# Local attention with two buffers for the gathered neighbourhoods instead of one

## What was changed

`windows` gets two halves, used by pairs of even and odd number. The gather of pair i waits for the reduction of pair i - 2 instead of that of pair i - 1, and each half has its own semaphore for landed gathers. VectorE's loop over the pairs, which was a loop on the device, is written out four times, because the half and the semaphore depend on i. The order of the issues on the queue, the sizes of the transfers and the work of the engines stay as they were.

```diff
-        windows = m.sb("windows", [P, 2 * NT, WIN * C])
+        windows = m.sb("windows", [P, 2, 2 * NT, WIN * C])
...
-        weights_in, frames_in, windows_in = m.sem("weights_in"), m.sem("frames_in"), m.sem("windows_in")
+        weights_in, frames_in = m.sem("weights_in"), m.sem("frames_in")
+        windows_in = m.sem("windows_in_even"), m.sem("windows_in_odd")
...
-                if i:
-                    sp.wait_ge(windows_used, i)
+                if i >= 2:
+                    sp.wait_ge(windows_used, i - 1)
                 for j in range(2):
                     src = x[2 * i + j]
                     src = bass.AP(src.tensor, src.offset, [[C, P], [P * C, NT], [1, WIN * C]])
-                    sp.dma_start(windows[:, NT * j:NT * j + NT, :], src).then_inc(windows_in, 16)
+                    sp.dma_start(windows[:, i % 2, NT * j:NT * j + NT, :], src).then_inc(windows_in[i % 2], 16)
...
-            with dve.Fori(0, PAIRS) as i:
+            for i in range(PAIRS):
...
-                dve.wait_ge(windows_in, i * 32 + 32)
-                rows = windows[:].rearrange("p t (s c) -> p (t s) c", c=C)
+                dve.wait_ge(windows_in[i % 2], (i // 2) * 32 + 32)
+                rows = windows[:, i % 2].rearrange("p t (s c) -> p (t s) c", c=C)
                 link(dve.tensor_tensor(rows, rows, soft[:].rearrange("p t s -> p (t s)").unsqueeze(2)
                                        .to_broadcast([P, 2 * NT * WIN, C]), ALU.mult))
                 dve.tensor_reduce(H[:, bass.ds(i * 2 * NT, 2 * NT), :],
-                                  windows[:].rearrange("p t (s c) -> p t c s", c=C), AX_X,
+                                  windows[:, i % 2].rearrange("p t (s c) -> p t c s", c=C), AX_X,
                                   ALU.add).then_inc(windows_used, 1)
```

## The program it belongs to

```python
N_B, L_IN, C, WIN = 8, 750, 64, 9          # batch, frames, channels, window
W = L_IN - WIN + 1                         # 742 positions
qry = x[:, 4:4 + W] @ W_qry                # the window's middle frame
key = x @ W_key
score[b, w, s] = v . tanh(qry[b, w] + key[b, w + s] + bias)     # s = 0 .. 8
p = softmax(score, axis=s)
H[b, w] = sum over s of p[b, w, s] * x[b, w + s]
```

## The kernel as it stood

| | before |
|---|---|
| time, median of 3 runs | 22554.7 us (22538.8 to 22566.53) |
| span of the profiled execution | 22538.0 us |
| busy: PE / PEld / DVE / ACT / POOL | 66% / 32% / 63% / 47% / 30% |
| DMA packets of the whole span | 450.03 MB, mean 20 GB/s |
| neighbourhood gathers (`tok_windows`) | 8 issues of 1669.5 KB |
| frame loads (`tok_frames`) | 8 issues of 187.5 KB |

### One profiled run, no edit

How to read it: one execution, slowest core, us unless ns; L and a number is a source line. 1 busy time by engine, 2 the same in 40 slices (tenths; PEclk the granted TensorE clock), 3 DMA queues, 4 the chain that set the end, 5 groups by cost and what they waited for, 6 DMA issues and landing times. The chain is left out here.

```text
span 22538.0 us, 368907 instructions
## 1 busy us (share of the span) xinstructions
PE 14834.0 (66%) x130417; PEld 7100.4 (32%) x130417; DVE 14098.6 (63%) x30345; ACT 10613.0 (47%) x13992; POOL 6833.0 (30%) x6158
## 2 busy tenths in 40 slices
PE   5999999999999999999977882222222222232313
PEld 3333333333333333333344551122111212121212
DVE  4776767767677776767745555555555555555554
ACT  2887878878787887878832441000000000000000
POOL 0000000000000000000000005777777777777776
PEclk6999999999999999999967885555555555555555
DMA  0000000000000000000000001111111111111111
GB/s 28 2 2 2 2 2 2 2 2 2 2 2 2 2 2 2 2 2 2 2 2 3 1 1 34 47 46 47 47 46 47 47 46 47 46 47 46 47 46 41
DMA packets 224104, 450.03 MB, mean 20 GB/s; under 512 B 116794, under 2 KB 117506, under 8 KB 221876
## 3 DMA queue, kind: packets, MB, share of 16 engines
q0 software_dynamic: 196608, 403.05, 6.8%
q1 hardware_dynamic: 25372, 19.88, 0.3%
HBM read 419.49 MB, written 1.52 MB: 19 GB/s over the span
## 5 line engine op out<-in xcount | busy, mean ns | idle before, releaser
L694 ACT ACTIVATE l_diff_a<-l_keys,l_qcol 128x742 f32 (+1 forms) x10752 | 8812.9, 904 | 842.3 <-PE l_p_dist L406 776.8
L578 DVE TENSOR_SCALAR l_diff_v<-l_keys,l_qcol 128x742 f32 (+1 forms) x12992 | 7129.2, 603 | 2566.8 <-PE l_p_dist L406 2506.2
L406 PE MATMUL l_p_dist<-l_diff_a,l_sel 128*32 128x371 f32 x43008 | 8547.6, 479 | 256.1 <-ACT l_diff_a L694 128.9
L406 PE MATMUL l_p_dist<-l_diff_v,l_sel 128*32 128x371 f32 x51968 | 8052.1, 479 | 0.0
L1375 POOL DMA_INDIRECT mem_got<-in_L_ffn_table_dram,mem_rows x6144 | 6817.9, 1110 | 1998.1 <-issue 1948.5
L406 PEld LDWEIGHTS l_p_dist<-l_diff_a,l_sel 128*32 128x32 f32 x43008 | 2550.7, 109 | 4264.5 <-issue 2969.3
L817 POOL IOTA moe_ids_int<- 106x56 int32 x1 | 0.2, 192 | 11451.3 <-POOLq L291 11451.3
L1423 PE MATMUL mem_p_t<-ident,mem_probs 128*128 128x128 f32 x1344 | 370.8, 421 | 3958.9 <-ACT mem_probs L1705 3956.8
L1597 DVE TENSOR_TENSOR mem_got<-mem_got,mem_share 128x2048 f32<-128x2048 f32 x384 | 881.4, 2295 | 3073.7 <-DMA mem_got<-in_L_ffn_table_dram,mem_rows 3058.5
L406 PEld LDWEIGHTS l_p_dist<-l_diff_v,l_sel 128*32 128x32 f32 x51968 | 2417.5, 110 | 29.6 <-issue 29.6
L1705 ACT ACTIVATE mem_probs<-mem_p_s,mem_top 128x128 f32<-128x128 f32 (+5 forms) x384 | 243.5, 634 | 4422.9 <-DVE mem_top L1607 4422.9
(11 more groups left out here) (379 smaller groups left out, 13834.0 us busy)
## 6 DMA issues: line engine op xcount, KB each, us to landing
mem_got<-in_L_ffn_table_dram,mem_rows POOLq DMA_INDIRECT x6144, 2.5
tok_windows<-in_x_dram SPq DMA_DIRECT2D x8, 1669.5 KB
tok_frames<-in_x_dram SPq DMA_DIRECT2D x8, 187.5 KB
out_dram<-H SPq DMA_DIRECT2D x1, 1484.0 KB
den_before<-den_xn SPq DMA_DIRECT2D x1, 1470.0 KB
moe_w<-in_L_ffn_W_dram SPq DMA_DIRECT2D x2, 256.0 KB
l_wqv_in<-in_L_attn_wqv_w_dram SPq DMA_DIRECT2D x1, 384.0 KB
mem_keys_in<-in_L_ffn_pk_keys_dram SPq DMA_DIRECT2D x1, 128.0 KB, 2.6
```

What stands on the lines that cost most here:

```text
L406: last = pe.matmul(p_dist[32 * g:32 * g + 32, base + half * BANK:base + half * BANK + HALF], weights, tile[:, half * HALF:(half + 1) * HAL ...
L578: dve.tensor_scalar(diff_v[:, n % V_RING, :], keys[:, h, :], qcol[:, h, pair:pair + 1], 0.0, ALU.subtract, ALU.max).then_inc(s["tiles_v"], 1)
L694: act.activation(diff_a[:, n % A_RING, :], keys[:, h, :], ACT.Abs, bias=qcol[:, h, pair:pair + 1], scale=-1.0).then_inc(s["tiles_a"], 1)
```

## Expected

The DMA queue bounds the local attention stage: a pair costs about 71 us instead of 91.0, so the stage ends near 315 instead of 375 us. The gain of 60 us gives 22,494 us, range 22,472 to 22,518.

## On the chip

Change in run time: -0.3%.

| | before | after |
|---|---|---|
| time, median of 9 runs each, same chip | 22566.53 us (22538.8 to 22583.65) | 22491.83 us (22467.52 to 22514.45) |
| span of the profiled execution | 22538.0 us | 22492.5 us |
| end of the local attention stage | 375.19 us | 314.21 us |
| VectorE's wait for gathers, four pairs | 133.9 us | 71.3 us |

The ratio after/before is 0.997, with a 95% interval from 0.9962 to 0.9979: the change makes the kernel faster by 47 to 86 us, some 0.3%. The medians are 75 us apart, and the stage that was changed ends 61.0 us earlier.

The account below looks back on a forecast made before the run.

Parts of the forecast that it names:

- The gathers set the pace within the stage, and the queue of transfers stays the limit: Local attention stage: gathers at 51 GB/s, VectorE busy 12.23 of 69 us; the queue limits the gain to 60 us.
- A pair costs about 71 us, the fourth gather lands near 292, the stage ends near 315: Local attention stage: transfers run back to back, 79 + 3 x 71 = 292, ending near 315 instead of 375 us.
- the latency of a fresh start: Transfers of a pair, local attention stage: without this latency, 72.7 us at most becomes about 71 us.
- The work on a pair takes 58 us: Local attention stage: about 35 us for scores plus 22.7 for multiply and reduction, some 58, less than the pair's transfers.
- The next stage could keep TensorE's lower clock for 220 us longer: Stage after local attention: work worth 110 us takes twice as long, giving 22,605 us; chance of slower 0.03.
- The later stages are otherwise the same: All stages after local attention: they start 60 us earlier and are otherwise unchanged.
- 22,494 us in all: Whole kernel: predicted time after a 60 us gain, range 22,472 to 22,518 us; chance of faster 0.85.

## Looking back

### Why the prediction was right

The main cause: with one buffer each gather was issued only after the reduction of the pair before it, and while VectorE multiplied and reduced, next to nothing was moving (10 GB/s from 80 to 101 us, 51 while a gather ran). With two buffers the next gather is issued some 22 us earlier (at 79.48 us instead of 101.41) and the queue never runs dry, so a pair costs its transfers, 70.8 us, instead of 91.0. With the change in place but the old wait put back alone, the stage ended at 375.00 us (375.19 before, 314.21 with the change) and the kernel took 22560.54 us, 0.9998 of the time before (0.9989 to 1.0008).

Point by point:

- *The gathers set the pace within the stage, and the queue of transfers stays the limit.* Right. VectorE's waits for gathers fell from 133.9 us to 71.3 and did not vanish. Issuing each gather as 96 and 10 rows, which changes neither bytes nor work, took the waits away altogether: with two buffers the stage ended at 242.07 us, and the kernel took 22440.75 us.
- *A pair costs about 71 us, the fourth gather lands near 292, the stage ends near 315.* Right: 70.9, 70.7 and 70.7 us per pair, 291.65, and 314.21. The step that made the sum good was to take the new period from the transfers (68.6 us from the issue of a gather to its use and 4.1 us by which the frames land behind it, less the latency of a fresh start) and not from the wait that was seen. The idle time before a multiply was 34 us, but the work of a pair, some 57 us, would only have set the pace once the transfers were shorter than that. The 20 us a pair that were won are 91.0 less 70.8. The 1.7 us or so taken off for the fresh start had no row behind them. In the trace's record of packets a gather now takes 66.6 to 66.7 us from first to last packet, and the next one begins 4.1 to 4.2 us later, behind the frames: 70.8 us, so 1.9 was the right allowance.
- *The work on a pair takes 58 us.* It takes 56.2 to 57.3, as the kernel with two buffers and with gathers issued as 96 and 10 rows shows, in which nothing waits for a gather.
- *The next stage could keep TensorE's lower clock for 220 us longer.* It did not. Before and after alike the granted clock was 0.50, the lower level of 1.2 GHz, in most of the next stage's first 60 us and 1.00 from 80 us on. Over its first 1685.8 us it was 0.96 of 2.4 GHz both before and after, with 1600.10 us of matmul busy time before and 1599.50 after.
- *The later stages are otherwise the same.* Nearly: from the end of the first stage to the start of the memory lookup it took 13239.2 us before (375.19 to 13614.36) and 13231.1 after (314.21 to 13545.33); the three experiments lie between the two, at 13233.0 to 13235.7, so nothing ties these 8 us to the change. In the profiled executions the memory stage then took 8923.6 us before and 8947.2 after, so those spans are only 45.5 us apart. This is no answer to the change: the same stage, in the same code, took 8956.7 us in the kernel with the wait put back, 8970.2 with two buffers and gathers issued as 96 and 10 rows, and 8955.1 with one buffer and such gathers. It varies by more than 40 us, and for that reason the 61.0 us are read from the end of the stage and not from the difference of two spans; the interval of the ratio, 47 to 86 us, holds them.
- *22,494 us in all.* The measured 22491.83 us is closer than the reasoning earned, and that is luck. The forecast took 60 us from 22554.7 us, the median of three runs; over nine runs the kernel before took 22566.53 us, 12 us more. The medians lie 75 us apart where the stage gained 61.0, and no row ties the other 14 us to the change. What bears the prediction out is the 61.0 us of the stage against the 60 forecast.

What the prediction did not say is why the gathers were slow. While one was in flight the DMA engines were busy for 0.13 to 0.15 of 16, the work of two and a bit; the rows that the prediction rested on showed that share (0.13) and it was not followed up. With each gather issued as 96 and 10 rows the share went to 0.94 and the rate from 54 to 185 GB/s. The Trainium skill's page "DMA: Bandwidth & Descriptors" (section "Why a DMA increments its semaphore by 16 and not by 1") says that a transfer is spread over the largest number of engines, up to 16, that divides its outermost sizes; by that rule 106 rows get two engines, 96 get sixteen and 10 get ten. The traces agree on the first two: the packets of a gather of 106 rows add up to 2.1 times the time from the first to the last of them, so about two were in flight at a time, and issued as 96 and 10 rows they add up to 14.5 to 15.5 times it. No run shows the ten of the 10 rows by itself.

So the second buffer treated the symptom. It won 61.0 us of the stage. The split into 96 and 10 rows alone, with one buffer, won 131.7 (375.19 less 243.46; the kernel took 22434.07 us), and the second buffer on top of the split 1.4 more, which the time of the whole kernel does not show (22440.75 us). The Trainium skill's page "Trainium Kernel Development and Optimization" (section "Best Practices") advises double buffering so that DMA overlaps with compute; here that holds as far as the transfer is longer than the work it can already hide behind, and with a gather of 18 to 19 us behind 35 us of scores there was nothing left to hide.

### What to carry to other kernels

When a second buffer is to hide a transfer, reckon the new period as the longer of all transfers of one round and all work of one round (here 70.8 us of transfers, and 57 us of work once the transfers were quick); the gain is the old period less that, not the wait that one sees (here 34 us seen, 20 won). Before buying a buffer, look at the DMA share while the transfer runs: a queue that always has work and still shows 0.14 of 16 engines leaves engines idle, and here splitting 106 rows into 96 and 10 won twice as much as the buffer and made it unnecessary. A long DMA issue on the queue's timeline was here the sign of a full queue and not of costly issuing: the two issues of a pair's frames took 42 to 45 us behind a gather in flight and 1.86 us with nothing ahead of them.

### What the runs showed of the hardware that was not expected

Issued as 96 and 10 rows and so spread over more engines, each packet of a gather took longer: 93 ns for 2304 bytes at 52 GB/s in all before, and 181 ns at 185 to 193 GB/s. The gather became 3.5 to 3.8 times quicker (17.7 to 19.1 us against 66.6 to 66.7 from first to last packet), not the seven times that the share of 0.14 seemed to offer. What limits it at that rate was not tried.
